# A group's last step split over ScalarE, GpSimd and VectorE

### What does this kernel compute?

```
y    = routed expert 1 + routed expert 2 + shared expert      # per token, 128 features
out  = y * 1 / (max(|y|, over the features) + 1e-6) + x1      # x1: what attention left, read back from memory
```

### Which lines change?

`fin` on VectorE keeps the reduction, the addition of 1e-6 and the reciprocal. A new stage `fmul` on ScalarE does the four multiplications from the PSUM bank into a buffer in SBUF (two buffers, in turn), which frees the bank. A new stage `fadd` adds x with one 128x512 addition: on GpSimd for even groups, on VectorE for odd ones. `fadd` of an even group is planned at time + 0.4, of an odd one at time + 3.9; `out` waits for it.

```diff
@@ -255,7 +255,9 @@
         plan.append((time - 2.2, len(plan), "fsum", f, 0))
         plan.append((time - .4, len(plan), "sum", f, 0))
         plan.append((time, len(plan), "fin", f, 0))
-        plan.append((time + .5, len(plan), "out", f, 0))
+        plan.append((time + .2, len(plan), "fmul", f, 0))
+        plan.append((time + (1.5 * FIN_STEP_LAST if f % 2 else .4), len(plan), "fadd", f, 0))
+        plan.append((time + (1.5 * FIN_STEP_LAST + .1 if f % 2 else .5), len(plan), "out", f, 0))
     return [(s, n, i) for _, _, s, n, i in sorted(plan)]
 
 
@@ -410,7 +412,7 @@
...
-        ar = sb("ar", [128, 4])
+        ar_ = [sb(f"ar{i}", [128, 4]) for i in range(2)]
...
@@ -655,7 +657,7 @@
                                     .rearrange("(b q) d -> q b d", b=GB)).then_inc(d_f[ff % NF], 16)
                 elif stage == "out":
                     ff, g = n, fin_group(n)
-                    e.wait_ge(v_fin, 7 * (ff + 1))
+                    e.wait_ge(v_add if ff % 2 else p_fin, ff // 2 + 1)
                     e.dma_start(out[GB * g:GB * g + GB].rearrange("b q d -> q b d"), fx_[ff % NFX][:, :, :]).then_inc(d_out0 if ff < NG - NFX else d_out, 16)
             e.wait_ge(d_out0, 16 * (NG - NFX))
             e.wait_ge(d_out, 16 * NFX)
@@ -778,6 +780,18 @@
                     if k >= RG:
                         e.wait_ge(m_dn, k - RG + 1)
                     e.activation(gh_[k % RG][:, :], gf_[k % 2][:, :], ACT.Copy).then_inc(a_hi, 1)
+                elif stage == "fmul":
+
+                    ff = n
+                    bk = banks[bank_of["sum", n, 0][0][0]][:, :]
+                    if ff == 0:
+                        e.wait_ge(m_yT, NT)
+                    e.wait_ge(v_fin, 3 * ff + 3)
+                    e.wait_ge(v_add if ff % 2 else p_fin, ff // 2)
+                    for b in range(GB):
+                        ins = e.activation(ye_[ff % 2][:, 128 * b:128 * b + 128], bk[:, 128 * b:128 * b + 128], ACT.Identity,
+                                           scale=ar_[ff % 2][:, b:b + 1])
+                    ins.then_inc(a_fm, 1)
 
         @block.vector
         def _(e):
@@ -1068,22 +1082,24 @@
                 elif stage == "fin":
                     ff = n
                     bk = banks[bank_of["sum", n, 0][0][0]][:, :].rearrange("p (b h) -> p b h", b=GB)
+                    e.wait_ge(m_fs, ff + 1)
+                    e.wait_ge(v_fin, 3 * ff)
+                    e.tensor_reduce(am[:, :], bk, AX.X, ALU.max, apply_absolute_value=True).then_inc(v_fin, 1)
+                    e.wait_ge(v_fin, 3 * ff + 1)
+                    e.tensor_scalar(am[:, :], am[:, :], 1e-6, None, ALU.add).then_inc(v_fin, 1)
+                    e.wait_ge(v_fin, 3 * ff + 2)
+                    e.wait_ge(a_fm, max(ff - 1, 0))
+                    e.reciprocal(ar_[ff % 2][:, :], am[:, :]).then_inc(v_fin, 1)
+                elif stage == "fadd" and n % 2:
+                    ff = n
                     fx = fx_[ff % NFX]
-                    e.wait_ge(m_fs, ff + 1)
+                    e.wait_ge(a_fm, ff + 1)
                     if ff < NFX:
                         e.wait_ge(d_fx, 16 * NFX)
                     else:
                         e.wait_ge(d_fx2, 16 * (NG - NFX))
-                    e.wait_ge(v_fin, 7 * ff)
-                    e.tensor_reduce(am[:, :], bk, AX.X, ALU.max, apply_absolute_value=True).then_inc(v_fin, 1)
-                    e.wait_ge(v_fin, 7 * ff + 1)
-                    e.tensor_scalar(am[:, :], am[:, :], 1e-6, None, ALU.add).then_inc(v_fin, 1)
-                    e.wait_ge(v_fin, 7 * ff + 2)
-                    e.reciprocal(ar[:, :], am[:, :]).then_inc(v_fin, 1)
-                    e.wait_ge(v_fin, 7 * ff + 3)
-                    for b in range(GB):
-                        e.scalar_tensor_tensor(out=fx[:, b, :], in0=bk[:, b, :], scalar=ar[:, b:b + 1], in1=fx[:, b, :],
-                                               op0=ALU.mult, op1=ALU.add).then_inc(v_fin, 1)
+                    e.tensor_tensor(fx[:, :, :], ye_[1][:, :].rearrange("p (b h) -> p b h", b=GB), fx[:, :, :],
+                                    ALU.add).then_inc(v_add, 1)
 
         @block.gpsimd
         def _(e):
@@ -1165,6 +1181,16 @@
                     e.wait_ge(d_f[n % NF], 32 * (n // NF + 1))
                     e.wait_ge(m_fs, max(n - NFS + 1, 0))
                     e.tensor_tensor(fs_[n % NFS][:, :, :], fa_[n % NF][:, :, :], fb_[n % NF][:, :, :], ALU.add).then_inc(p_fs, 1)
+                elif stage == "fadd" and n % 2 == 0:
+                    ff = n
+                    fx = fx_[ff % NFX]
+                    e.wait_ge(a_fm, ff + 1)
+                    if ff < NFX:
+                        e.wait_ge(d_fx, 16 * NFX)
+                    else:
+                        e.wait_ge(d_fx2, 16 * (NG - NFX))
+                    e.tensor_tensor(fx[:, :, :], ye_[0][:, :].rearrange("p (b h) -> p b h", b=GB), fx[:, :, :],
+                                    ALU.add).then_inc(p_fin, 1)
 
         @block.tensor
         def _(e):
@@ -1215,7 +1241,7 @@
                 elif stage == "yT":
                     e.wait_ge(v_yo, TILES[n][1] + 1)
                 elif stage == "sum":
-                    e.wait_ge(v_fin, 7 * (n + 1))
+                    e.wait_ge(a_fm, n + 1)
 
             def take(stage, n, i):
                 (b, had), = bank_of[stage, n, i]
```

More of the change, by code:

```diff
@@ L484, in xattn_moe_kernel @@
         d_out, d_out0 = sem("d_out"), sem("d_out0")
-        p_set, p_vz, p_kb, p_qb, p_rs1, p_rs2, p_xb, p_cut, p_wl, p_fs = map(
-            sem, ("p_set", "p_vz", "p_kb", "p_qb", "p_rs1", "p_rs2", "p_xb", "p_cut", "p_wl", "p_fs"))
+        p_set, p_vz, p_kb, p_qb, p_rs1, p_rs2, p_xb, p_cut, p_wl, p_fs, p_fin = map(
+            sem, ("p_set", "p_vz", "p_kb", "p_qb", "p_rs1", "p_rs2", "p_xb", "p_cut", "p_wl", "p_fs", "p_fin"))
         v_set, v_msk, v_id, v_bob, v_km, v_vis, v_poi = map(sem, ("v_set", "v_msk", "v_id", "v_bob", "v_km", "v_vis", "v_poi"))
@@ L494, in xattn_moe_kernel @@
         v_top, v_pos, v_idx, v_pad, v_bar, v_tab = map(sem, ("v_top", "v_pos", "v_idx", "v_pad", "v_bar", "v_tab"))
[L495 to L499, removed]
+        v_xl, v_id2, v_wm, v_ws, v_lo, v_ye, v_yo, v_fin, v_add = map(
+            sem, ("v_xl", "v_id2", "v_wm", "v_ws", "v_lo", "v_ye", "v_yo", "v_fin", "v_add"))
+        a_id, a_xh1, a_xT, a_K, a_Q, a_V, a_ex, a_U, a_oc, a_oT, a_xh2, a_x2T, a_er, a_wh, a_xh, a_ge, a_hi, a_fm = map(
+            sem, ("a_id", "a_xh1", "a_xT", "a_K", "a_Q", "a_V", "a_ex", "a_U", "a_oc", "a_oT", "a_xh2", "a_x2T", "a_er", "a_wh", "a_xh", "a_ge", "a_hi", "a_fm"))
         m_vis, m_bo, m_xT, m_K, m_Q, m_V, m_A, m_nT, m_B, m_PV, m_tz, m_tO, m_wo, m_x2T, m_rt, m_rk = map(
```

### Where does the old version spend its time?

How to read it: one execution, slowest core, us unless ns; L and a number is a source line. 1 busy time by engine, 2 the same in 40 slices (tenths; PEclk the granted TensorE clock), 3 DMA queues, 4 the chain that set the end, 5 groups by cost and what they waited for, 6 DMA issues and landing times.

```text
span 889.9 us, 21772 instructions
## 1 busy us (share of the span) xinstructions
PE 811.4 (91%) x7005; PEld 550.0 (62%) x7005; DVE 647.1 (73%) x1767; ACT 652.0 (73%) x1185; POOL 555.9 (62%) x647
## 2 busy tenths in 40 slices
PE   3799999999999999999886659999999999999994
PEld 1345555555555555555455538888888888888673
DVE  6555667777687876866664646877877777787797
ACT  3478887877778778786596729988888888889630
POOL 7367565787878888776566743156566665657531
PEclk9899999989999999998898969999999999999998
DMA  4433543352222222221101124567677787891973
GB/s 121 162 120 106 180 142 117 103 167 62 60 77 74 58 83 79 62 67 45 33 20 58 46 97 163 217 235 262 242 256 249 247 284 265 305 296 47 248 231 106
DMA packets 101383, 128.84 MB, mean 145 GB/s; under 512 B 21144, under 2 KB 81368, under 8 KB 95256
## 3 DMA queue, kind: packets, MB, share of 16 engines
q1 hardware_dynamic: 92183, 108.04, 38.1%
q0 software_dynamic: 9088, 19.42, 6.2%
HBM read 78.79 MB, written 40.56 MB: 134 GB/s over the span
## 4 chain that ended last, share of the span: by engine, by line
PE 61%; DVE 10%; issue 10%; POOL 8%; ACT 7%; another core or an unknown queue 2%; SPq 0%; DMA 0%; ACTq 0%; DVEq 0%; POOLq 0%
PE bank L1296 8%; PE bank L1281 6%; POOL y_scratch L1162 5%; ACT prob L734 5%; PE bank L1378 4%; PE bank L1376 4%; PE bank L1377 4%; PE bank L1389 4%; PE bank L1387 4%; PE bank L1388 4%; PE bank L1301 3%; PE bank L1313 3%; PE bank L1274 3%; PE bank L1256 2%
## 5 line engine op out<-in xcount | busy, mean ns | idle before, releaser
L734 ACT ACTIVATE prob<-bank,padb,sc 120x512 f32<-120x512 f32 x256 | 178.1, 776 | 78.8 <-PE bank L1301 78.3
L1162 POOL DMA_INDIRECT y_scratch<-yo,ti x156 | 156.2, 1001 | 122.2 <-DVE yo L1067 86.2
L1140 POOL TENSOR_SCALAR_AFFINE_SELECT prob<-prob 120x512 f32<-120x512 f32 x256 | 161.6, 634 | 87.3 <-ACT prob L734 81.7
L804 DVE TENSOR_REDUCE nm<-bank 128x4 f32<-128x480 f32 x256 | 150.4, 652 | 68.2 <-PE bank L1281 61.9
L1046 DVE TENSOR_TENSOR gl<-gf,gh 128x512 fp32r<-128x512 f32 x220 | 152.3, 694 | 59.4 <-ACT gh L780 53.8
L1155 POOL DMA_INDIRECT xs_scratch<-x2r,idx x128 | 127.7, 998 | 45.0 <-issue 33.0
L780 ACT ACTIVATE gh<-gf 128x512 fp32r<-128x512 f32 x220 | 138.5, 629 | 5.1
L1296 PE MATMUL bank<-qblk,kT 32*120 32x512 f32 x512 | 115.5, 652 | 0.1
L775 ACT ACTIVATE gf<-bank,wt 128x512 f32<-128x512 f32 x156 | 105.8, 678 | 0.2
L775 ACT ACTIVATE gf<-bank,shb 128x512 f32<-128x512 f32 x64 | 43.6, 681 | 42.6 <-remote 16.4
L1281 PE MATMUL bank<-kblk,qT 32*128 32x480 f32 x512 | 72.8, 635 | 1.2 <-DMA kblk<-kT 1.2
(11 more groups left out here) (194 smaller groups left out, 1668.5 us busy)
## 6 DMA issues: line engine op xcount, KB each, us to landing
wt<-w_scratch SPq DMA_DIRECT2D x39, 1032.0 KB
xt<-xs_scratch SPq DMA_DIRECT2D x39, 280.0 KB
w_scratch<-x2t SPq DMA_DIRECT2D x8, 1024.0 KB
wt<-y_scratch SPq DMA_DIRECT2D x28, 256.0 KB, 4.6
xs_scratch<-padc SPq DMA_DIRECT2D x15, 280.0 KB, 3.8
x<-in_x SPq DMA_DIRECT2D x16, 256.0 KB, 3.2
qblk<-qT SPq DMA_DIRECT2D x64, 64.0 KB
x_scratch<-x SPq DMA_DIRECT2D x16, 256.0 KB, 2.4
```

The costliest lines, as they stand in the source:

```text
L734: e.activation(prob[u % NP][0:LK, :], banks[bi][0:LK, :], ACT.Exp, scale=sc[0:LK, 0:1], bias=padb[0:LK, t:t + 1]).then_inc(a_ex, 1)
L804: e.tensor_reduce(nm[:, g, i // 2, :], bk[:, 0:480].rearrange("p (j k) -> p j k", j=4), AX.X, ALU.max, negate=True).then_inc(v_mx, 1)
L1140: e.affine_select(out=pv, in_=pv, compare_op=ALU.is_ge, fill=0.0, base=0, pattern=[[0, 4], [1, 128]], channel_multiplier=-1).then_inc(p_cu ...
L1162: e.indirect_dma_start(y_dram, bass.IndirectOffsetOnAxis(ap=ti_[r % NWS][:, c:c + 1], axis=0), yo_[r % NYO][:, c, :], None).then_inc(d_y[r ...
```

### How fast was the old version?

| | |
|---|---|
| time, median of 3 runs | 890.43 us (888.97 to 890.55) |
| profiled execution: its own time, its span | 891.62 us, 889.9 us |
| granted TensorE clock over the span | 0.965 |
| busy over the whole span: TensorE, VectorE, ScalarE, GpSimd | 91%, 73%, 73%, 62% |
| busy in 840 to 870 us (30 us): the same four | 29.62, 28.92, 10.36, 14.36 us |
| busy in 870 to 890 us (20 us): the same four | 7.98, 15.45, 0.00, 0.67 us |

### What happened to the run time?

Slower: a run takes 2.5% more time than it did.

| | before | with the change |
|---|---|---|
| time, median of 10 runs on the same chips | 890.6 us (888.4 to 894.0) | 914.12 us (909.12 to 916.35) |
| ratio to before, 95% interval | | 1.0253 (1.0229 to 1.0278) |
| profiled execution: its own time, its span | 891.62, 889.9 us | 916.0, 914.3 us |
| start of the first, ninth and last `sum` | 830.89, 863.80, 876.07 us | 829.45, 879.18, 905.45 us |
| from the first `sum` to the end of the span | 59.0 us | 84.9 us |

The change made the kernel 2.5% slower, and all of it lies behind the first `sum`. The distances between three starts and the end give the account (after minus before): first to ninth `sum` 49.73 - 32.91 = +16.8 us, ninth to last 26.27 - 12.27 = +14.0 us, last `sum` to the end 8.85 - 13.83 = -5.0 us, and the first `sum` came 1.4 us earlier. Together +24.4 us, the difference of the spans.

The account below looks back on a forecast made before the run. VectorE was taken to bound the kernel behind the experts, a finish every 2.4 us. 890 + 17 (expert stretch) + 13 to 24 (behind experts) - 5 (lag) gave 915 to 926 us; predicted 918, range 903 to 930.

Parts of the forecast that it names:

- That GpSimd would become part of the finish's loop, and the kernel slower: On GpSimd, an even group's addition of x holds up later half-sums, so TensorE waits; 918 us, chance of slower 0.86.
- Four even groups cost 4.3 us each, 17 us: In the expert stretch, an even group's sum to the next takes 9 us, 4.65 before; 17 us in all.
- Behind the experts 13 to 24 us more: From the first of the eight last sums to the last, 25 to 36 us instead of 12.25.
- The lag behind the last sum falls from 13.8 to 8.5 us: From the last sum to the kernel's end, 8.5 us instead of 13.8, entered as 5 us won.
- Were nothing else moved, 884 us: With VectorE relieved and nothing else moved, the end follows the last sum at 876.1, giving 884 us; chance of faster 0.10.

### Why the forecast held, and where its steps did not

**Main cause.** Each engine goes through its stages in one fixed order. On GpSimd the change put the addition of x of an even group ahead of the half-sums of the groups behind it. (A half-sum is the sum of a group's two routed halves, which TensorE's sum takes in.) That addition waits for TensorE's sum, VectorE's maximum and ScalarE's multiplication of its own group; TensorE's sum of a group behind waits for its half-sum. GpSimd, which had been up to four groups ahead, became a part of the loop. TensorE's waits for it rose from 1.9 to 21.1 us, and the kernel from 890.6 to 914.1 us. With nothing but the half-sums put earlier in GpSimd's order the ratio to before was 1.0001 instead of 1.0253; with all sixteen additions on GpSimd it was 1.0357, with all on VectorE 0.9982. The Trainium skill, page "PSUM — Partial Sum Buffer", section "Engine vs sequencer instructions", says that the queues of ScalarE, VectorE and GpSimd are strictly first in, first out. The trace agrees: GpSimd stood idle for 10.78 us ahead of such an addition with half-sums right behind it.

**That GpSimd would become part of the finish's loop, and the kernel slower: right.** It was forecast from the place of the addition in GpSimd's order and from durations, with 918 us; 914.12 was measured. That the number came so near is in part luck: the forecast gave 30 to 41 us to TensorE's waiting between the first and the last sum, and measured were 18.0 us more waiting and 12.8 us of slower work.

**"Four even groups cost 4.3 us each, 17 us" in the expert stretch (from the first sum to the ninth, while most of the time TensorE still has expert tiles between the sums): the sum held (16.8 us), its make-up did not.** From an even group's sum to the next, 9 us were forecast; for groups 0, 2 and 4 it was 9.1, 7.5 and 7.4. These distances grew by 4.5, 2.9 and 2.8 us for groups 0, 2 and 4 and by 0.1 for group 6, whose successor's half-sum came first in the order: 10.3 us. The other 6.5 us are in the distances from odd groups to even ones (+1.7, +1.1, +1.6, +2.2), which the forecast left unchanged. In the first three TensorE never stood idle and ran at a granted clock of 0.67 to 0.77; the last holds a wait of 2.07 us for group 8's half-sum, which stood behind the addition of x of group 6.

**What was missing is the clock.** The forecast counted only waits. Between the first and the ninth sum the granted clock fell from 1.00 to 0.86 (the levels are 2.4 and 1.2 GHz), from there to the last sum from 1.00 to 0.79, after pauses of TensorE of 2.1 to 3.3 us; for nearly the same instructions TensorE was busy 12.8 us longer. With two idle-filling matrix multiplications in each of seven waits the clock was 0.96 and 1.00, and from the first sum to the end it took 75.9 us instead of 84.9; the ratio to before was 1.0158 (1.0111 to 1.0205) instead of 1.0253 (1.0229 to 1.0278). So about 9 of the 24 us were this, with room for 4 to 13 by the intervals of the two ratios (an estimate). The Trainium skill, page "TensorE: Matmul & The Clock Gate", section "What's actually happening", says that the clock gate goes by how busy the engine has been of late. The trace agrees: 1.00 in these stretches without the pauses, 0.86 and 0.79 with them. So waiting cost more here than the wait.

**"Behind the experts 13 to 24 us more": +14.0 us.** There the addition of x of an even group and the half-sum of the group behind it have the same planned time. The tie fell so that the half-sum came first, the cheap side. A pair of groups took 7.5 to 8.4 us, 7.7 forecast. Two errors nearly cancelled in it: four ScalarE instructions took 1.14 us together and not 4 x 0.46 = 1.84, since they start some 0.26 us apart ((1.14 - 0.37) / 3) while one lasts 0.37; and a sum took 3.05 us at the lower clock, in the one turn followed step by step, where 1.8 was put.

**"The lag behind the last sum falls from 13.8 to 8.5 us": right in size.** It was 8.85 us, with the same two errors in it: the last sum took 3.1 us where 1.8 was put, ScalarE 1.14 where 1.84 was.

**"Were nothing else moved, 884 us", that is, without the loop on GpSimd the change would gain 6 us: wrong.** With the half-sums put earlier nothing was gained (ratio 1.0001), and with all additions of x on VectorE neither (0.9982, interval 0.9958 to 1.0007). In the second of these the stretch behind the experts was 5.1 us shorter, as forecast, but the expert stretch 4.7 us longer: TensorE waited 3.6 us for an expert tile that stood on ScalarE behind a multiplication waiting for a sum. It is the same kind of coupling, on ScalarE. With the half-sums put earlier the same wait was 2.3 us, the expert stretch 3.5 us longer and the rest 2.8 us shorter. That this wait is what takes most of the gain is read from the two traces; it wasn't tried by moving the multiplication in ScalarE's order.

### What carries over to other kernels?

Before moving a late step to an idle engine, look at what that engine does ahead of time, and for whom: in a fixed order, one instruction that waits for the current item ends its lead, and whoever lived on that lead waits too. Moving the producer's stages earlier in the same order cost nothing here and took away the whole loss. And price a new wait of TensorE above its length: the work behind it can run at the lower clock.

### What did the runs show of the hardware?

- With pauses of TensorE of 2.1 to 3.3 us, one in every 7.5 to 15 us, the mean granted clock was 0.86 and 0.79 in the two stretches between the first and the last sum; it was 1.00 in both without them. Behind the 2.06 us pause at 886.64 us the eight short matrix multiplications of a sum took 1.92 us at a granted clock of 0.50 (the 1.2 GHz level), against 1.05 at 1.00.
- VectorE's addition of 1e-6 to a 128x4 tile in SBUF took 0.17 us, but 1.18 us from 885.35 us on, until 886.53, beside a GpSimd addition of 128x512 that ran from 885.24 to 886.51 us (the chain of waits gives it 1.27 us); the reduction from PSUM took 0.69 us in both cases. The Trainium skill, page "SBUF — State Buffer", section "Who interferes with whom", tells of a port pair shared by VectorE and GpSimd, which goes to one of them for a whole instruction, and lists such single-source operations among those that can take it and, for this chip, the reduction as one that never contends; the trace agrees. It is nothing that the change brought: before, the same addition took 1.27 us at 867.64 us, beside a half-sum. And it was no part of the loop: from 877 us on the longer ones (0.56 to 1.18 us) were those of groups 7, 9, 11 and 13, for which no addition on GpSimd waits.
- Four ScalarE multiplications of 128x128 out of PSUM, with a scale for each partition, took 1.14 us together.
